# Scratch fills between GpSimd's indirect transfers, and early scores on four banks

## The chip, the core and the metric

The kernel runs as one program on one core of a Trainium2 chip. The core has TensorE (PE in the profile, its weight loads PEld), VectorE (DVE), ScalarE (ACT), GpSimd (POOL), and SyncE (SP), which here only issues transfers. TensorE writes into eight PSUM banks. The metric is the device time of one execution in microseconds (us); lower is better.

## The reference

Sixteen sequences of 256 tokens with 128 channels pass through two layers. Each layer is attention with 16 heads of 8 channels, a residual sum with a layer norm, then a mixture of experts, a second residual sum and norm. Layer 0 is causal and has 8 experts, two of them for each token; layer 1 is not causal and has 15 experts, three for each token, and a shared expert that every token passes through.

```python
x = L0_attn_x                                              # (16, 256, 128)
x = _layernorm(x + _L0_attn_ref(x, w_qkv, w_out))          # softmax(q k^T / sqrt(8)) v, causal
x = _layernorm(x + _L0_ffn_ref(x, ...))                    # top 2 of 8: relu(x w1 + b1) w2 + b2, weighted
x = _layernorm(x + _L1_attn_ref(x, ...))                   # with biases, not causal
x = _layernorm(x + _L1_ffn_ref(x, ...))                    # top 3 of 15: gelu(g) * xh * mult, and the shared expert
```

## The kernel before, in words

**Batches.** One batch is one sequence in one layer: a = 0 to 15 in layer 0, a = 16 to 31 in layer 1. The core is one pipeline in which several batches are under way. For a batch, `load_xT` brings the transposed input, `qk` and `v` project it, `spread_parts` and `stack` bring queries and keys, split into three bf16 parts, through memory into the tile `QK`. `scores` (a, p) is then one of eight steps p, each for two heads: in layer 0 four matmuls that write the causal mask (L1145) and four that add the scores (L1160) into the two PSUM banks of `pair_S`. VectorE's `row_max` (L1377) reads the pair and so frees it. After eight of them `max_neg`, `max_T` (L1169) and a transfer from ScalarE's queue (L1006, `QK<-mrow`) put the row maxima beside the keys; `scores_T` (L1182) makes the transposed scores in `pair_T`, `exp` on ScalarE (L1016) reads that pair, and `weigh_V` (L1201) multiplies with the values. Projection, norm and routing follow.

**Experts.** Routing gives each token a slot in a page of 256 tokens of one expert. GpSimd writes tokens to their slots with indirect transfers (`scatter`, L940, `xs<-X,ypos`: 4 for a batch of layer 0, 6 in layer 1). Beforehand `clear_xs` (SyncE, L779) zeroes the slots. Pages are loaded (`x_load`, `w_load`), computed (`page_T`, `fc1` L1283, `activate`, `fc2` L1295) and stored (`page_store`, L848, `yd<-yb`). GpSimd brings each token's results back (`gather`, L954, `G<-yd,ypos`: 4 or 6 for a batch), VectorE adds them with weights (`combine`, L1582), and a norm follows, whose power of -1/2 is GpSimd's (`inverse_std`, L902; L893 and L896 for the last norm). Layer 0 has two groups of 8 batches with 23 pages each, mixed into the attention. Layer 1 has one group of 16 batches with 62 pages after the attention; its first `x_load` waits for all 96 scatters of the layer, and batch b's gathers wait for the first 3(b + 1) + 14 pages. The shared expert (`shared_fc1` L1306, `shared_fc2` L1318, `shared_add` L1598) fills TensorE around the start of these pages.

**The order.** Nothing is ordered by hand. `plan()` lists every step with its engine, an assumed duration, what it waits for, the bank it takes and frees, and a due time; the due times come from the table `PRM`. `lay_out()` plays a list schedule through: at each point it takes the engine whose next step can begin first, and among the steps that can begin about then the one that is due first. Each engine then issues its steps in that order, one after the other, so a step that waits holds up everything behind it on its engine. Before the change the planner takes a GpSimd transfer for 1.26 us and nothing between two of them.

Of the kernel before, what the change touches and what calls it, by code (L numbers as in the profile page):

```python
# [13 lines left out]
NB = 16  # L14
# [166 lines left out]

def before_pair(a, p):

    m = NH * a + 2 * p - PSLOTS
    return "weigh_V", m // NH, m % NH // BURST
# [14 lines left out]
def shared_y_bank(b):  # L200
# [4 lines left out]
       "period": (54.7, 172.97, 48.69), "first": (41.09, 104.79, 200.21, 48.39),  # L205
       "lag_s": (5.54, 120.23, 66.02, 41.35), "step_s": (4.17, 7.43, 1.54, 9.66),
       "lag_t": (82.1, 39.66, 361.77, 59.25), "step_t": (2.73, 2.32, 4.39, 8.67),
       "lag_o": (16.89, 83.52, 103.33, 109.25), "v": (84.7, 112.54, 96.1, 287.67),
       "lag_r": (48.91, 163.62, 83.83, 193.65), "pre": (69.02, 272.0), "pre_w": (18.27, 12.73), "gap": 42.8,
# [8 lines left out]
       "shift": (-56.55, 13.34, -20.5, -39.47, 29.84, -24.78, -31.68, 60.0, 2.08, 0.29, -13.09, -60.0, -52.6, -59.19, -16.46, -59.75, -47.66, -53.51, -33.1, -2.4, -40.96, 33.59, -39.74, -60.0, -21.98, -47.42, -59.83, -45.0, -58.38, -37.69, 16.95, 32.92),  # L218
       "ld": (8.95, 27.99, 180.81, 0.39, 22.94), "clear": (26.88, 322.48), "comb": 22.86}


def plan():
# [4 lines left out]
    def add(due, on, busy, tail, name, *x, after=(), bank=None, frees=None):  # L227
        steps[(name,) + x] = (due, on, busy * (PRM["pe"] if on == "PE" else 1.0), tail, after, bank, frees)
# [12 lines left out]
    def attention(a, t):  # L241
# [22 lines left out]
        for p in range(NP):  # L264
            add(t, "PE", S, 0.25, "scores", a, p, after=[("stack", a), ("max_T", a - 2)], bank="S0")
            add(t + 0.4, "DVE", (0.98, 1.25)[L], 0.1, "row_max", a, p, after=[("scores", a, p)], frees="S0")
            t += PRM["step_s"][ph]
# [121 lines left out]
    for k in range(len(FILL_STEPS)):  # L389
        add(PRM["clear"][0] + PRM["clear"][1] * k, "SP", 0.5, 3.5, "clear_xs", k, after=[("stack", 1 + k // 2)])  # L390
# [19 lines left out]
ENGINES = ("PE", "DVE", "ACT", "POOL", "SP")  # L410
TILING = {"scores": 1, "scores_T": 1, "weigh_V": 2}
SWITCH = 0.1


def lay_out(steps):
# [19 lines left out]
    engine_free = {on: 0.0 for on in can_go}  # L435
    bank_free = {k: 0.0 for k in BANKS}
    finish, order, tiling = {}, [], 0
    while len(order) < len(steps):
        best = None
        for on, queue in can_go.items():  # L440
            begins = {}
            for key, ready in queue.items():
                bank = steps[key][5]
                if turn[series(key)] == key and (bank is None or bank_free[bank] is not None):
                    begins[key] = max(ready, engine_free[on], bank_free[bank] if bank else 0.0)
# [9 lines left out]
        turn[series(key)] = next(turns[series(key)], None)  # L455
        order.append((at, key))
# [38 lines left out]
def build(nc, x_in, xT_in, cols_in, rows_in, bmat_in, wqk_in, wvo_in, w0_in, w1_in, w2_in, b2_in, sw1_in, out):  # L495
    ctx = ExitStack()
    with ctx:
# [67 lines left out]
        zeros = sb("zeros", [D, T])  # L565
        bvb = sb("bvb", [D, D])
# [133 lines left out]
        out_stored = signal("out_stored")  # L700

# [162 lines left out]
        def _(pool):  # L864
# [9 lines left out]
            for i in range(NQK):  # L874
                for lane in range(2):
                    at = lane * HALF + HALF // 2
                    pool.memset(QK[at:at + HALF // 2, i, 1, :, :].bitcast(F32), TWO_ONES).then_inc(cleared.sem, 1)

# [48 lines left out]

            def scatter(a, blk, k):
# [14 lines left out]
            def gather(q, blk, k):  # L943
# [7 lines left out]
                elif L == 1:  # L951
# [7 lines left out]
                      "route_diff": route_diff, "route_pos_mul": route_pos_mul, "scatter": scatter, "gather": gather})  # L959
# [136 lines left out]
        def _(pe):  # L1096
# [52 lines left out]
            def scores(a, p):  # L1149
                banks = free("S0"), free("S1")  # L1150
# [12 lines left out]
                held["S0"] = held["S1"] = maxed.sem, maxed.at(a, p + 1)  # L1163
# [172 lines left out]
        def _(dve):  # L1336
# [34 lines left out]
            def row_max(a, p):  # L1371
# [4 lines left out]
                S = pair["S"][:, :].rearrange("p (r c) -> p r c", r=2)[:, :, 0:n * w].rearrange("p r (a c) -> p r a c", a=n)  # L1376
# [305 lines left out]
```

## Time and profile before

| | |
|---|---|
| median of 3 runs | 942.56 us (941.63 to 944.31) |
| the profiled execution, its own time | 945.59 us |
| its span in the trace | 943.3 us |
| PE busy | 763.2 us (81%) |
| DVE busy | 658.8 us (70%) |
| ACT busy | 499.9 us (53%) |
| POOL busy | 429.9 us (46%) |

Busy shares are means over stages with different limits. The program has five: a start of about 60 us, in which the first batches have nothing to overlap with; layer 0's attention; a long middle in which layer 0's experts run beside attention; the rest of layer 1's attention, to about 728 us; then layer 1's experts, and from about 897 us only the gathers, sums and norms of the last batches. What bounds a stage is read from the chain of waits and from the windows of that stage.

### The profile page before, as it was taken

What the parts mean: (1) busy time and instruction counts of PE and PEld (TensorE: products, weight loads), DVE (VectorE), ACT (ScalarE), POOL (GpSimd) and SP (SyncE); (2) the same over time, 40 slices, a digit from 0 to 9 for tenths busy, and PEclk for the clock granted to TensorE, in tenths of its full rate; (3) what the DMA queues carried; (4) which work ended last, traced back from release to release, by engine and by line L of the source; (5) the groups of instructions that cost most, each with busy time, mean ns of one, the idle gap of its engine ahead of it and who ended that gap; (6) DMA issues with size and microseconds to landing.
All of it is one profiled execution on the core that took longest, in us unless ns stands there. A gap on an engine that the chain in (4) does not pass through costs nothing.

```text
span 943.3 us, 23097 instructions
## 1 busy us (share of the span) xinstructions
PE 763.2 (81%) x7666; PEld 521.8 (55%) x7666; DVE 658.8 (70%) x1916; ACT 499.9 (53%) x971; POOL 429.9 (46%) x654
## 2 busy tenths in 40 slices
PE   4578878878899998888998898878878699899910
PEld 2346655545677665545675564444434597788710
DVE  1558868555477887878886788889884444578853
ACT  2136646534466676756675767578555344344400
POOL 4001423322013664663446575551677600777774
PEclk9999989877999999978999999899886889999965
DMA  5976676765856573546586564334213179898722
GB/s 118 199 209 157 179 207 161 170 168 129 210 147 203 135 166 70 125 99 177 157 210 172 138 155 110 80 70 88 52 52 108 39 217 287 267 287 252 208 82 69
DMA packets 118772, 144.51 MB, mean 153 GB/s; under 512 B 13155, under 2 KB 92673, under 8 KB 118657
## 3 DMA queue, kind: packets, MB, share of 16 engines
q1 hardware_dynamic: 106689, 121.27, 49.3%
q0 software_dynamic: 10240, 20.99, 8.2%
q8 instruction: 64, 1.05, 0.5%
q10 hardware_dynamic: 1728, 0.79, 0.4%
q14 instruction: 51, 0.42, 0.1%
HBM read 89.78 MB, written 54.41 MB: 153 GB/s over the span
## 4 chain that ended last, share of the span: by engine, by line
PE 40%; DMA 15%; DVE 14%; issue 11%; POOL 8%; ACT 5%; SPq 3%; ACTq 1%; POOLq 0%; DVEq 0%
PE bank_O L1201 8%; DMA G<-yd,ypos 6%; DVE mp L1377 6%; PE bank_N L1295 4%; PE pair_S L1160 4%; ACT P L1016 4%; PE pair_T L1182 4%; DMA xT<-xT_in 4%; POOL G L954 4%; PE bank_FH L1283 3%; POOL xs L940 3%; PE bank_M L1122 2%; PE pair_S L1145 2%; PE pair_T L1145 2%; DVE X L1582 2%
## 5 line engine op out<-in xcount | busy, mean ns | idle before, releaser
L1377 DVE TENSOR_REDUCE mp<-pair_S 128x6 f32<-128x768 f32 (+1 forms) x256 | 278.4, 1088 | 93.4 <-PE pair_S L1160 89.9
L1016 ACT ACTIVATE P<-pair_T 128x768 f32<-128x768 f32 (+1 forms) x256 | 234.5, 916 | 97.8 <-PE pair_T L1182 71.8
L954 POOL DMA_INDIRECT G<-yd,ypos x160 | 155.5, 972 | 104.5 <-DMA yd<-yb 56.4
L940 POOL DMA_INDIRECT xs<-X,ypos x160 | 158.5, 991 | 82.9 <-issue 41.8
L1201 PE MATMUL bank_O<-P,V 128*18 128x256 f32 (+1 forms) x2048 | 132.0, 407 | 3.6 <-ACT P L1016 3.6
L1182 PE MATMUL pair_T<-QK 51*128 51x256 bf16 (+1 forms) x1024 | 99.8, 272 | 21.4 <-ACT P L1016 20.9
L1160 PE MATMUL pair_S<-QK 48*128 48x256 bf16 (+1 forms) x1024 | 101.8, 278 | 16.5 <-DVE mp L1377 16.3
L1201 PEld LDWEIGHTS bank_O<-P,V 128*18 128x18 f32 x2048 | 60.0, 109 | 57.5 <-issue 33.6
L899 POOL TENSOR_TENSOR rstd<-mv,half 128x2 f32<-128x2 f32 x48 | 10.1, 211 | 177.6 <-DVE mv L1426 177.2
L1582 DVE SCALAR_TENSOR_TENSOR X<-G,wk,X 128x128 f32<-128x128 f32 x160 | 57.5, 360 | 38.2 <-DMA G<-yd,ypos 34.7
L1182 PEld LDWEIGHTS pair_T<-QK 51*128 51x128 bf16 x1024 | 48.7, 99 | 41.7 <-ACT P L1016 30.6
L1145 PE MATMUL pair_S<-bmat 64*128 64x256 bf16 (+1 forms) x512 | 48.1, 267 | 28.7 <-DVE mp L1377 21.3
L1160 PEld LDWEIGHTS pair_S<-QK 48*128 48x128 bf16 x1024 | 41.2, 101 | 44.5 <-DVE mp L1377 27.1
L1122 PE MATMUL bank_M<-xT,wqk 128*128 128x256 f32 x128 | 44.0, 475 | 19.8 <-DMA xT<-xT_in 15.1
L1295 PE MATMUL bank_N<-W,hT 128*128 128x128 f32 x368 | 53.9, 291 | 3.3 <-DVE X L1410 3.1
L1295 PEld LDWEIGHTS bank_N<-W,hT 128*128 128x128 f32 x368 | 47.5, 199 | 11.3 <-issue 5.9
L1051 ACT ACTIVATE X<-X,rstd 128x128 f32<-128x128 f32 x96 | 41.9, 486 | 20.9 <-POOL rstd L904 20.5
L1023 ACT ACTIVATE OT<-bank_O 128x256 f32<-128x256 f32 x64 | 24.4, 381 | 52.9 <-PE bank_O L1201 52.2
L1145 PE MATMUL pair_T<-bmat 64*128 64x128 bf16 (+1 forms) x512 | 46.4, 259 | 7.2 <-ACT P L1016 5.5
L1283 PE MATMUL bank_FH<-xpT,W 128*128 128x256 f32 x184 | 51.9, 406 | 0.0
L1145 PEld LDWEIGHTS pair_S<-bmat 64*128 64x128 bf16 x512 | 18.4, 98 | 50.8 <-DVE mp L1377 32.7
L1068 ACT ACTIVATE hT<-bank_FH,W 128x256 f32<-128x256 f32 x92 | 38.6, 473 | 13.4 <-PE bank_FH L1283 12.9
(169 smaller groups left out, 1401.2 us busy)
## 6 DMA issues: line engine op xcount, KB each, us to landing
QK<-wtab SPq DMA_DIRECT2D x62, 257.0 KB, 4.0
W<-w_in SPq DMA_DIRECT2D x46, 321.0 KB, 4.7
yd<-yb SPq DMA_DIRECT2D x53, 256.0 KB, 4.1
stk<-parts SPq DMA_DIRECT2D x32, 384.0 KB
QK<-stk SPq DMA_DIRECT2D x64, 192.0 KB
xs<-zeros SPq DMA_DIRECT2D x19, 512.0 KB, 6.2
xp<-xs SPq DMA_DIRECT2D x33, 256.0 KB, 4.1
QK<-stk SPq DMA_DIRECT2D x64, 128.0 KB
```

What stands on the lines that cost most here:

```text
L940: pool.indirect_dma_start(xs[g % 2][0:reach(a) * PAGE], bass.IndirectOffsetOnAxis(ypos[L][:, 2 * b + blk, k:k + 1], 0), X[:, 2 * b + blk, ...
L954: pool.indirect_dma_start(G[i][:, blk, k, :], None, yd[g][0:reach(q) * PAGE], bass.IndirectOffsetOnAxis(ypos[L][:, 2 * b + blk, k:k + 1], 0))\
L1016: act.activation(P[:, i:i + 2, 0:n], pair["T"][:, :].rearrange("p (h c) -> p h c", h=2)[:, :, 0:n], ACT.Exp, scale=SCALE)\
L1122: m = pe.matmul(M[:, side * T:(side + 1) * T], wqk[:, L, side * D:(side + 1) * D], xT[:, a % 2, :])
L1145: pe.matmul(diagonal(banks[lane])[:, :, at:at + n], pick[i][rows, :], m[rows, :].unsqueeze(1).broadcast_to((HALF, 2, n)), start=(i == 0), ...
L1160: m = pe.matmul(banks[lane][:, o:o + n], QK[rows, a % NQK, 0, p, qb * D:(qb + 1) * D], QK[rows, a % NQK, 1, p, 0:n], start=(a >= NB), stop ...
L1182: m = pe.matmul(banks[lane][:, o:o + n], QK[rows, a % NQK, 1, p, kb * D:(kb + 1) * D], QK[rows, a % NQK, 0, p, T - n:T], start=(a >= NB), ...
L1201: m = pe.matmul(O[32 * j:32 * j + VW, q:T], w, x, start=(kb == 0 and lane == 0), stop=(kb == 1 and lane == 1), skip_group_check=True)
L1283: m = pe.matmul(H[:, c * T:(c + 1) * T], w_of(n)[:, c * D:(c + 1) * D], xpT[:, n % RT, :])
L1295: m = pe.matmul(Y[:, blk * D:(blk + 1) * D], hT[:, n % RH, c, blk * D:(blk + 1) * D], w[:, W_2[L] + c * D:W_2[L] + (c + 1) * D], start=(c ...
L1377: dve.tensor_reduce(mp[:, a % 2, 0:n, :, 0, p].rearrange("p a r -> p r a"), S, AX.X, ALU.max, negate=True)\
L1582: dve.scalar_tensor_tensor(out=t, in0=G[i][:, blk, k, :], scalar=wk[L][:, b, blk, k:k + 1], in1=t, op0=ALU.mult, op1=ALU.add).then_inc(sig ...
```

## The change

Five edits come together.

1. **Pauses on GpSimd.** A new step `pause(n, us)` fills part of a scratch tile `idle` (128 x 1536 words) with zeros. The planner keeps `since`, the GpSimd work since the last indirect transfer, and `running`, how many transfers ran without enough work between them. Before the third of such a run it puts a pause that makes `since` up to 1.2 us for a scatter and for a layer 0 gather, and to 0.6 us for a layer 1 gather. A pause waits for the pause before it. The resulting program has 109 of them.
2. **Early scores on both pairs.** For the batches 0 and 1, steps with odd p use `pair_T` instead of `pair_S`, in `scores`, in `row_max` and in the planner.
3. **Later clearing.** `clear_xs` k may start after `stack` 2 + k // 2 instead of 1 + k // 2.
4. GpSimd waits once at the start until its own clearing of `QK` is done.
5. **A new table `PRM`.** All due times change, so the order of nearly all steps does.

```diff
+def scores_pair(a, p):
+    return "T" if a < 2 and p % 2 else "S"
...
-       "period": (54.7, 172.97, 48.69), "first": (41.09, 104.79, 200.21, 48.39),
+       "period": (60.46, 170.98, 47.0), "first": (40.17, 34.56, 70.66, 0.0),
...
-            add(t, "PE", S, 0.25, "scores", a, p, after=[("stack", a), ("max_T", a - 2)], bank="S0")
+            add(t, "PE", S, 0.25, "scores", a, p, after=[("stack", a), ("max_T", a - 2)], bank=scores_pair(a, p) + "0")
...
-        add(PRM["clear"][0] + PRM["clear"][1] * k, "SP", 0.5, 3.5, "clear_xs", k, after=[("stack", 1 + k // 2)])
+        add(PRM["clear"][0] + PRM["clear"][1] * k, "SP", 0.5, 3.5, "clear_xs", k, after=[("stack", 2 + k // 2)])
...
+PAUSES = {"scatter": (1.2, 1.2), "gather": (1.2, 0.6)}
+RUN = 2
...
+                    pause = max(0.0, pause_before(key) - since) if running == RUN else 0.0
+                    begins[key] = max(ready, engine_free[on] + pause, bank_free[bank] if bank else 0.0)
...
+        if on == "POOL":
+            if not pause_before(key):
+                since += busy
+            else:
+                if running == RUN and pause_before(key) > since:
+                    order.append((at, ("pause", pauses, round(pause_before(key) - since, 2))))
+                    pauses += 1
+                running = running + 1 if running < RUN and since < pause_before(key) else 1
+                since = 0.0
...
+            def pause(n, us):
+                if n:
+                    pool.wait_ge(paused.sem, n)
+                pool.memset(idle[:, 0:int(200 * max(us - 0.1, 0.0)) * 6 + 6], 0.0).then_inc(paused.sem, 1)
...
             def scores(a, p):
-                banks = free("S0"), free("S1")
+                k = scores_pair(a, p)
+                banks = free(k + "0"), free(k + "1")
```

What stands on GpSimd where the last scatters end and the gathers of layer 1 begin, before (`eqr` belongs to the routing of batch 31, `xs<-X` are scatters, `G<-yd` gathers, `rstd` the power for a norm):

```order
L924 TENSOR_TENSOR eqr<-eq,rk 128x90
L940 DMA xs<-X,ypos 15872x128 x6
L954 DMA G<-yd,ypos 128x128 x39
L893 TENSOR_TENSOR rstd<-rstd,half 128x2x2
L954 DMA G<-yd,ypos 128x128 x12
```

and with the change:

```order
L952 TENSOR_TENSOR eqr<-eq,rk 128x90
L959 MEMSET idle 128x486
L973 DMA xs<-X,ypos 15872x128 x2
L959 MEMSET idle 128x1320
L973 DMA xs<-X,ypos 15872x128 x2
L959 MEMSET idle 128x1320
L973 DMA xs<-X,ypos 15872x128 x2
L959 MEMSET idle 128x606
L987 DMA G<-yd,ypos 128x128 x2
```

The six scatters and the 96 gathers, which stood in rows of 6, 39 and 12, now stand in twos with a fill between; in the gathers there are 40 fills of 606 words, and a power stands in place of a fill elsewhere.

GpSimd's last rows, before:

```order
L954 DMA G<-yd,ypos 128x128 x12
L893 TENSOR_TENSOR rstd<-rstd,half 128x2x2
L954 DMA G<-yd,ypos 128x128 x9
L893 TENSOR_TENSOR rstd<-rstd,half 128x2x2 x2
L896 TENSOR_TENSOR rstd<-rstd,half 128x2 x2
```

and with the change:

```order
L921 TENSOR_TENSOR rstd<-rstd,half 128x2x2
L987 DMA G<-yd,ypos 128x128 x2
L959 MEMSET idle 128x606
L987 DMA G<-yd,ypos 128x128 x2
L959 MEMSET idle 128x606
L987 DMA G<-yd,ypos 128x128 x2
L924 TENSOR_TENSOR rstd<-rstd,half 128x2
L987 DMA G<-yd,ypos 128x128 x2
L924 TENSOR_TENSOR rstd<-rstd,half 128x2
```

Three of the four powers that stood behind the last gather now stand among the gathers, so that eight stand there instead of five.

TensorE's first scores, before (each step is two rows of masks from `bmat` and two of scores from `QK`; `bank_M<-xT,wqk` is the `qk` of a later batch):

```order
L1145 MATMUL pair_S<-bmat 128x2x128 x2
L1145 MATMUL pair_S<-bmat 128x2x64 x2
L1160 MATMUL pair_S<-QK 128x128 x2
L1160 MATMUL pair_S<-QK 128x256 x2
L1122 MATMUL bank_M<-xT,wqk 128x256 x2
L1145 MATMUL pair_S<-bmat 128x2x128 x2
```

and with the change:

```order
L1178 MATMUL pair_S<-bmat 128x2x128 x2
L1178 MATMUL pair_S<-bmat 128x2x64 x2
L1194 MATMUL pair_S<-QK 128x128 x2
L1194 MATMUL pair_S<-QK 128x256 x2
L1178 MATMUL pair_T<-bmat 128x2x128 x2
L1178 MATMUL pair_T<-bmat 128x2x64 x2
L1194 MATMUL pair_T<-QK 128x128 x2
L1194 MATMUL pair_T<-QK 128x256 x2
L1155 MATMUL bank_M<-xT,wqk 128x256 x2
```

Two steps in a row no longer share a pair. Before the first `max_T` stand 12 steps and two later `qk` instead of 9 steps and two; between it and the first `scores_T` stand five steps and one `qk`.

## Rows read from the trace of the kernel before

**Rows 1.** The page, section 4: the chain that ended last, by engine.

```profile
PE 40%; DMA 15%; DVE 14%; issue 11%; POOL 8%; ACT 5%; SPq 3%; ACTq 1%; POOLq 0%; DVEq 0%
```

**Rows 2.** Windows: length, then busy us of PE, PEld, DVE, ACT, POOL; PEclk, DMA.

```profile
21.00:61.00 40.00, 26.93 (x226) 14.75 (x229) 21.86 (x30) 8.37 (x13) 0.00 (x0) 1.00 0.89 221
...
728.00:754.00 26.00, 18.90 (x93) 15.28 (x85) 9.93 (x41) 11.35 (x21) 17.61 (x23) 0.83 0.13 43
...
...
897.00:929.60 32.60, 2.86 (x18) 2.17 (x16) 16.66 (x59) 0.95 (x2) 25.48 (x27) 0.61 0.28 81
```

**Rows 3.** POOL's groups from 803 to 930 us: count, busy, mean; idle before, releasers.

```profile
L954 POOL DMA_INDIRECT G<-yd,ypos x96 | 92.2, 961 | 79.2 <-DMA yd<-yb 51.8 <-issue 22.0 <-DVE X L1582 5.2
```

**Rows 4.** Timeline of POOL in the gathers: start, us, instruction, idle before it.

```profile
803.51 0.99 POOL L954 DMA_INDIRECT G<-yd,ypos  x1 [50.86 <-DMA yd<-yb]
...
851.38 0.94 POOL L954 DMA_INDIRECT G<-yd,ypos  x1 [0.30 <-issue]
852.34 1.14 POOL L893 TENSOR_TENSOR rstd<-rstd,half 128x4 f32<-128x4 f32 x1
853.67 1.01 POOL L954 DMA_INDIRECT G<-yd,ypos  x1 [0.19 <-issue]
...
928.58 1.01 POOL L954 DMA_INDIRECT G<-yd,ypos  x1 [0.31 <-issue]
929.61 2.03 POOL L893 TENSOR_TENSOR rstd<-rstd,half 128x4 f32<-128x4 f32 x2
```

**Rows 5.** Timeline of PE and DVE, two early scores steps.

```profile
25.87 0.50 PE L1145 MATMUL pair_S<-bmat 64*128 64x256 bf16 x4 [1.15 <-DVE mp L1377]
26.14 0.55 PE L1160 MATMUL pair_S<-QK 48*128 48x128 bf16 x4
...
26.73 0.96 DVE L1377 TENSOR_REDUCE mp<-pair_S 128x6 f32<-128x768 f32 x1 [0.41 <-PE pair_S L1160]
...
27.84 0.50 PE L1145 MATMUL pair_S<-bmat 64*128 64x256 bf16 x4 [1.14 <-DVE mp L1377]
```

**Rows 6.** The chain of waits in the start.

```profile
21.15 0.50 PE pair_S L1145 x4
...
21.97 2.00 PE bank_M L1122 x4
...
41.21 0.35 PE bank_M L1169 x2
...
43.36 7.60 DMA QK<-mrow
51.00 0.50 PE pair_T L1145 x4
...
94.18 1.06 PE bank_M L1122 x4
```

**Rows 7.** The chain of waits from 100 to 260 us, shares by line.

```profile
by line: DMA xT<-xT_in 20.7%; PE bank_O L1201 10.0%; issue 7.3%; PE bank_M L1122 5.8%; DMA stk<-parts 5.1%; ACT P L1016 4.9%; PE pair_T L1145 4.4%; SPq L760 3.3%; PE pair_T L1182 3.1%; PE pair_S L1145 2.8%; DVE mp L1377 2.5%; POOL xs L940 2
```

**Rows 8.** POOL's busy time in layer 1's attention.

```profile
446.00:744.00 298.00, 171.51 (x274) 0.91 0.44 113
```

**Rows 9.** POOL's fills of the tile V at the start: ns min/median/max, form.

```profile
L869 POOL MEMSET V<- x3: 594/594/594, 1.1 to 2.5; 128x594 f32 x3
```

**Rows 10.** The chain of waits near the end: start, us, what.

```profile
921.03 2.48 DMA G<-yd,ypos
```

**Rows 11.** Timeline of DVE behind the last gather.

```profile
930.70 1.62 DVE L1437 TENSOR_SCALAR X<-X,mv,rstd 128x128 f32<-128x128 f32 x6 [1.16 <-POOL rstd L893]
...
932.24 1.12 DVE L1582 SCALAR_TENSOR_TENSOR X<-G,wk,X 128x128 f32<-128x128 f32 x3
```

**Rows 12.** Timeline of POOL, the first of the last six scatters.

```profile
745.32 1.01 POOL L940 DMA_INDIRECT xs<-X,ypos  x1 [1.15 <-DVE ypos L1529]
```

**Rows 13.** The chain of waits behind them, the landing of the last.

```profile
751.69 2.25 DMA xs<-X,ypos
```

**Rows 14.** The instructions of the clearing, line L779: ns min/median/max.

```profile
L779 SPq DMA_DIRECT2D xs<-zeros x22: 519/654/6804, 30.2 to 210.4; - x22
```

More of the change, by code:

```diff
@@ L204 @@
 PRM = {"l_stack": 6.92, "l_max": (8.35, 7.31), "l_x": (1.9, 4.76), "l_w": (8.38, 3.27), "l_y": (4.27, 2.1),
[L205 to L209 removed]
[8 rows of a table removed]
[L218 to L219 removed]
+       "period": (60.46, 170.98, 47.0), "first": (40.17, 34.56, 70.66, 0.0),
+       "lag_s": (117.54, 184.12, 188.11, 110.49), "step_s": (9.91, 1.67, 0.0, 5.33),
+       "lag_t": (49.28, 148.28, 358.5, 209.95), "step_t": (3.17, 0.53, 0.0, 0.0),
+       "lag_o": (6.74, 23.57, 144.64, 32.95), "v": (335.68, 257.82, 31.1, 86.76),
+       "lag_r": (22.12, 0.0, 46.74, 132.06), "pre": (42.78, 252.05), "pre_w": (73.1, 23.21), "gap": 19.4,
[8 rows of a table added]
+       "shift": (-38.19, -42.26, -51.83, -44.31, -26.52, -59.52, -24.3, 5.02, 2.46, -28.81, -23.86, -20.74, -30.48, 40.3, -6.84, -41.71, 15.21, -27.29, 31.55, -38.07, -22.69, 6.55, 48.32, 53.82, -37.27, -12.35, -37.47, 52.21, -48.65, -34.5, -60.0, 37.37),
+       "ld": (18.07, 10.68, 152.19, 2.46, 29.96), "clear": (0.32, 218.27), "comb": 56.84}
 def plan():
@@ L264, in attention @@
         for p in range(NP):
-            add(t, "PE", S, 0.25, "scores", a, p, after=[("stack", a), ("max_T", a - 2)], bank="S0")
-            add(t + 0.4, "DVE", (0.98, 1.25)[L], 0.1, "row_max", a, p, after=[("scores", a, p)], frees="S0")
+            add(t, "PE", S, 0.25, "scores", a, p, after=[("stack", a), ("max_T", a - 2)], bank=scores_pair(a, p) + "0")
+            add(t + 0.4, "DVE", (0.98, 1.25)[L], 0.1, "row_max", a, p, after=[("scores", a, p)], frees=scores_pair(a, p) + "0")
             t += PRM["step_s"][ph]
@@ L410, with pause_before @@
 ENGINES = ("PE", "DVE", "ACT", "POOL", "SP")
+PAUSES = {"scatter": (1.2, 1.2), "gather": (1.2, 0.6)}
+RUN = 2
 TILING = {"scores": 1, "scores_T": 1, "weigh_V": 2}
 SWITCH = 0.1
+def pause_before(key):
+    if key[0] not in PAUSES:
+        return 0.0
+    return PAUSES[key[0]][key[1] // NB]
 def lay_out(steps):
@@ L435, in lay_out @@
     engine_free = {on: 0.0 for on in can_go}
+    since, running, pauses = 9.0, 0, 0
     bank_free = {k: 0.0 for k in BANKS}
     finish, order, tiling = {}, [], 0
-    while len(order) < len(steps):
+    while len(finish) < len(steps):
         best = None
@@ L565, in build @@
         zeros = sb("zeros", [D, T])
+        idle = sb("idle", [D, 6 * T])
         bvb = sb("bvb", [D, D])
@@ L700, in build @@
         out_stored = signal("out_stored")
+        paused = signal("paused")
         def last_norm(k, q):
@@ L958, in _ @@
             run_plan({"residual_bias": residual_bias, "inverse_std": inverse_std,
-                      "route_diff": route_diff, "route_pos_mul": route_pos_mul, "scatter": scatter, "gather": gather})
+                      "route_diff": route_diff, "route_pos_mul": route_pos_mul, "scatter": scatter, "gather": gather, "pause": pause})
         @block.scalar
@@ L1375, in row_max @@
                 n, w = (3, D) if a < NB else (2, T)
-                S = pair["S"][:, :].rearrange("p (r c) -> p r c", r=2)[:, :, 0:n * w].rearrange("p r (a c) -> p r a c", a=n)
+                S = pair[scores_pair(a, p)][:, :].rearrange("p (r c) -> p r c", r=2)[:, :, 0:n * w].rearrange("p r (a c) -> p r a c", a=n)
                 dve.tensor_reduce(mp[:, a % 2, 0:n, :, 0, p].rearrange("p a r -> p r a"), S, AX.X, ALU.max, negate=True)\
```

4 lines of the change are left out of this document (2 added, 2 removed), and 16 rows, old and new, of the table PRM.

## The prediction

> **What bounds the kernel now.** I read the chain of waits first [rows 1]. TensorE holds 40% of it, but GpSimd, busy less than half of the time, holds 8%. The windows by stage say where [rows 2]: from 897 us TensorE has almost nothing left (2.9 us in 32.6) while GpSimd is still busy for 25.5 of 32.6, and the run ends 13.7 us behind its last gather. So the last stage is GpSimd's. The groups of that stage [rows 3] and the timeline [rows 4] show how: from 803.51 us, when the store of the 17th page ends a wait of 50.9 us, 96 gathers run to 929.6 with no gap over 0.31 us. Each takes 0.96 us, and about 0.30 us passes before the next, put down to "issue": no transfer or engine is waited for. The stage is 126.1 us long because 96 gathers and five powers take that long. Anything that GpSimd does more in it lengthens the run by its full size. That is the stage to watch, since the change puts 40 fills there.
>
> The other stages look different. In the start [rows 2, 5, 6] TensorE and VectorE take turns on one pair of banks. In layer 0's attention the chain goes through transfers [rows 7], and GpSimd is on it only in places. In layer 1's attention GpSimd is busy 171.5 us of 298 [rows 8], with the rest of the time as slack.
>
> **The gathers' pauses.** A fill of 594 words took 594 ns [rows 9], so one of 606 words takes an estimated 0.61 us. What it costs between two gathers is read from the power that already stands between two of them [rows 4]: the gathers begin at 851.38 and 853.67, 2.29 us apart, where 1.25 us is usual; the operation of 1.14 us added 1.04, since the gap of 0.30 falls to 0.19, and the gather behind it took 1.01 instead of 0.95. So a fill adds its own time less 0.04: 0.57 us. Bounds are 0.50, if the gather behind it keeps 0.95, and 0.66, if the fill's wait on the semaphore of the fill before costs a tenth. The first of the 40 stands before the first gather, where GpSimd waits for a store anyhow, and is free. The other 39 cost 39 x 0.57 = **22.2 us** (19.5 to 25.7). Nothing hides them: the order of the pages on TensorE up to the 17th is the same as before, and it is that page's store that lets the gathers begin.
>
> Three powers move from behind the last gather to between gathers, each 1.04 us as above: **+3.1 us**. In return the last sum no longer waits. Before, the last gather began at 928.58; one that began at 921.03 had landed after 2.48 us [rows 10], so its data was there at about 931.1, while VectorE, busy with norms that the late powers had released, began the last sum at 932.24 [rows 11]: **-1.2 us**.
>
> The Trainium skill (SBUF — State Buffer, section Who interferes with whom) says that a VectorE instruction in a mode that uses two ports and a GpSimd instruction exclude each other, and names tensor_scalar as one that can enter such a mode. The norms of this stage are tensor_scalar, so by that rule the fills and the norms would hold each other up. Six norms ran beside two powers at 930.7 in 1.62 us, which shows no such wait [rows 11, 4]. A fill writes without reading, though, and no row has one beside a norm: with 32 norms of 0.27 us (1.62 / 6) at stake, at most 32 x 0.27 = 8.6 us would come on top. I take none of it and let it widen the range upward.
>
> **The last scatters.** Layer 1's pages begin when the last scatter has landed, and the chain goes that way [rows 12, 13]: six scatters from 745.32, and the last takes 2.25 us to land, at 753.94; TensorE is busy for only 18.9 of the 26 us up to there [rows 2]. Among those six scatters stand fills of 486, 1320 and 1320 words. The first falls into the 1.15 us in which GpSimd waits for VectorE's `ypos` [rows 12] and is free. The others cost an estimated 1.32 - 0.04 by the size of the fill on the rate of rows 5, 1.28 each: **+2.6 us**.
>
> **The start.** A step of the early scores takes 1.97 us (25.87 to 27.84) [rows 5]: masks and scores on TensorE about 0.85, row maxima 0.96, one after the other on one pair, with TensorE waiting 1.15. With two pairs the step takes the longer of the two, some 1.0 us. From the first score to the first `max_T` 20.1 us passed (21.15 to 41.21) [rows 6]. Now TensorE has twelve steps of 0.85 and two `qk` of 2.0 in front of it, 14.2 us if nothing waits; VectorE has ten row maxima of 0.96 and, for the splitting of a later batch, some three instructions at that window's mean of 0.73 (21.86 / 30), about 12. So the maxima leave some 5 to 6 us sooner. Their transfer took 7.60 us [rows 6] while the transfer engines were 89% busy [rows 2]; a clearing and part of the loads move behind it, which may give some of it back. The next work on TensorE, five steps and a `qk`, fits under that transfer, and it is work done early: at the first `scores_T` the program stands three steps further, some 3 us. So 5.5 and 3, less 0.5 for the loads, give **-8 us**; the upper bound, -5, has the loads give 3.5 back. The lower, -14, is for the clock: `qk` takes 2.00 us at 21.97 and 1.06 at 94.18 [rows 6], so the start runs at 1.2 GHz, and if a denser TensorE is granted 2.4 GHz earlier, 12 of the 26.93 us that TensorE is busy there [rows 2] at half their time would give 6 more; the rows don't show that it would be granted.
>
> **The middle, 61 to 728 us.** Here the new order and the 67 other pauses act, and no row prices an order. The pauses add work to GpSimd, about 44 us in layer 1's attention (40 fills, mostly of 1320 words), beside 171.5 us busy in 298 [rows 8] and some 0.3 us of issue for each transfer. That still fits, but each pause delays what stands behind it in GpSimd's queue: the powers, for which the norms on ScalarE wait, the routing steps, for which VectorE and the scatters wait. Against that, the order has been laid out knowing the pauses, and the five loads of xT that hold 20.7% of the chain from 100 to 260 us, 33 us [rows 7], leave room: the new order puts a few more steps between a `v` and the `qk` that follows its buffer. I take **0**, between -15 and +12.
>
> **Sum.** 22.2 + 3.1 - 1.2 + 2.6 - 8 + 0 = +18.7 us. The terms are read from the profiled execution (945.59 us, span 943.3), 3.0 us over the median of the runs; they are differences, so I put them on the median: 942.6 + 18.7 = **961 us**, 2.0% slower.
>
> **Rivals.**
>
> *The pauses free the transfer queues (faster).* SyncE's clearing instructions take 0.65 us in the middle of their spread but up to 6.80 [rows 14], and the chain from 100 to 260 us has a SyncE issue of 3.3% and xT loads of 33 us [rows 7]; over the whole run SyncE's issue is 3%, 28 us [rows 1]. If runs of scatters are what blocks SyncE, scatters in twos and later clearing would give this back. The Trainium skill (DMA: Bandwidth & Descriptors, section Queues, rings and completion order) has each transfer engine go round the queues a packet at a time, so that a run of indirect transfers would take turns from SyncE's; by it the pauses help there. Against it: all clearings lie between 30.2 and 210.4 us [rows 14], where a batch has only four scatters, and their own number stays. From 18.7 it takes more than 21.5 us to come out faster; all of SyncE's 28 us gives 961 - 28 = 933. A third to two thirds of it gives 942 to 952. I give 0.16 to at least 16 us back, of which 0.10 is faster.
>
> *The pauses in the gathers are hidden.* If the gathers could begin some 25 us sooner, before page 17 or with TensorE's pages further ahead, the tail would be TensorE's and the run would gain the start alone: 942.6 - 8 = 935. For it speaks only that due times changed; against it that the page order up to the 17th page did not. 0.06.
>
> *GpSimd becomes the bound in layer 1's attention (slower still).* If a third of the 67 pauses of the middle, some 70 us, ends up on the chain, +23: about 984. It decides where a power or a routing step waits behind scatters on TensorE's account. 0.12.
>
> **How the numbers follow.** The forecast itself, 950 to 973, has 0.66: the gathers' price is sure, the middle is not. Faster by over 0.3%, which is about what can be told from no change here (under 939.7): 0.10 + 0.06 + 0.01 = 0.17. Within 0.3% (939.7 to 945.4): 0.05. Slower: 0.78. The range from 938 to 976 leaves out the two faster cases, less what they have above 938 (0.10 remains), and most of the last rival (0.10).
>
> **What would show it.** In the profile after: gathers in pairs 1.25 us apart, with about 1.8 us from the second to the next pair; the time from first to last gather at about 150 us instead of 126; the first `max_T` near 35 us and the first `scores_T` near 43; the last scatter landed within 13 us of 753.94 - 8 + 2.6 = 748.5, and 11 us behind the start of the first of its six, instead of 8.6 (745.32 to 751.69 + 2.25) [rows 12, 13]. The forecast is wrong if it has landed before 735 us, or if the time between first and last gather stays near 126 us.

## The result, and the profile after

The changed kernel takes 991.9 us (median of ten runs, 985.2 to 996.9), the kernel before beside it 943.4. The ratio is 1.0509 (95% interval 1.0468 to 1.0549): 5% slower, where 961 us was forecast with a range up to 976. The profiled execution took 988.25 us, its span is 986.2, 42.9 more than before.

The chain of waits of the changed kernel by engine, to be held against [rows 1]:

```profile
PE 38%; DVE 16%; DMA 13%; POOL 12%; issue 12%; ACT 4%; SPq 3%; ACTq 1%; POOLq 1%; DVEq 0%
```

GpSimd went from 8% of 943 us to 12% of 986, about 75 to 118 us, and SyncE's issue kept its 3%. To see where the time went, both runs are cut at the same places of the program: where `weigh_V` of batch 15 ends, of batch 23, of batch 31. Columns are the window, its length, busy us (instructions) of PE, PEld, DVE, ACT and POOL, the granted clock, the share and the rate of the transfer engines. Before:

```profile
0.00:388.10 388.10, 320.69 (x3952) 218.52 (x3952) 256.62 (x688) 201.36 (x394) 119.96 (x218) 0.94 0.67 163
388.10:583.40 195.30, 174.23 (x1624) 109.37 (x1626) 157.28 (x441) 131.42 (x254) 112.72 (x178) 0.92 0.61 154
583.40:728.50 145.10, 115.40 (x1201) 59.92 (x1197) 116.51 (x375) 94.89 (x158) 79.02 (x133) 0.86 0.30 73
728.50:943.30 214.80, 152.89 (x900) 134.03 (x897) 128.37 (x413) 72.21 (x165) 118.20 (x128) 0.87 0.61 188
```

The changed kernel, cut at the same four places:

```profile
0.00:371.50 371.50, 307.98 (x3889) 207.03 (x3889) 245.08 (x681) 197.17 (x382) 137.97 (x227) 0.93 0.67 166
371.50:586.90 215.40, 186.22 (x1673) 113.38 (x1672) 162.55 (x447) 136.10 (x266) 137.77 (x205) 0.88 0.57 140
586.90:749.90 163.00, 132.58 (x1214) 66.73 (x1210) 119.03 (x376) 96.07 (x158) 107.46 (x161) 0.78 0.32 77
749.90:986.20 236.30, 154.39 (x900) 131.39 (x897) 130.59 (x413) 71.93 (x165) 147.15 (x171) 0.83 0.57 170
```

The four differences are -16.6, +20.1, +17.9 and +21.5 us. The last is the tail that the forecast was built on. The second and third, 38 us, lie in the middle, to which it gave 0. The first looks like a gain, but is partly work put off: TensorE did 63 fewer matmuls there (3889 instead of 3952) and 62 more in the next two windows. In the third, the columns to compare are PE's busy time and its clock: 1.1% more instructions took 17 us longer, at a granted clock of 0.78 instead of 0.86.

The gathers look as forecast. GpSimd's timeline in the changed kernel (start, us, instruction, idle before it), the first gathers and the last, against [rows 4]:

```profile
824.29 1.00 POOL L987 DMA_INDIRECT G<-yd,ypos  x1 [46.84 <-DMA yd<-yb]
825.59 0.96 POOL L987 DMA_INDIRECT G<-yd,ypos  x1 [0.30 <-issue]
826.55 0.63 POOL L959 MEMSET idle<- 128x606 f32 x1
827.34 0.95 POOL L987 DMA_INDIRECT G<-yd,ypos  x1 [0.17 <-issue]
828.60 0.96 POOL L987 DMA_INDIRECT G<-yd,ypos  x1 [0.30 <-issue]
...
972.46 1.07 POOL L987 DMA_INDIRECT G<-yd,ypos  x1 [0.30 <-DVE X L1616]
```

Two gathers with a fill between begin 1.75 us apart (825.59 and 827.34), without one 1.26: a fill of 0.63 adds about 0.50, since the gap shrinks from 0.30 to 0.17. From the first gather to the last 148.2 us pass instead of 125.1. The last six scatters, against [rows 12, 13], first the timeline of GpSimd and then the chain:

```profile
767.32 1.04 POOL L973 DMA_INDIRECT xs<-X,ypos  x1 [0.71 <-issue]
...
769.62 1.21 POOL L959 MEMSET idle<- 128x1320 f32 x1
...
```

```profile
775.88 2.25 DMA xs<-X,ypos
```

From the first scatter to the landing of the last 10.8 us pass (767.32 to 778.13) instead of 8.6; but the landing itself is 24.2 us later than before (753.94), where the forecast had it 5 us earlier.

### The profile page after: what moved, and what is told of

Its sections match the earlier page's. It is cut to its first block, busy times and chain, and to the rows that moved or that the text cites. A ratio compares the mean times of both kernels' runs of the same rounds, so it can differ in the third digit from the quotient of the medians.

```text
span 986.2 us, 23207 instructions
## 1 busy us (share of the span) xinstructions
PE 781.2 (79%) x7666; PEld 518.5 (53%) x7666; DVE 657.3 (67%) x1916; ACT 501.3 (51%) x971; POOL 530.4 (54%) x763
## 4 chain that ended last, share of the span: by engine, by line
PE 38%; DVE 16%; DMA 13%; POOL 12%; issue 12%; ACT 4%; SPq 3%; ACTq 1%; POOLq 1%; DVEq 0%
DMA G<-yd,ypos 9%; PE bank_O L1235 8%; DVE mp L1411 6%; POOL xs L973 4%; PE bank_FH L1317 3%; PE pair_S L1194 3%; POOL G L987 3%; PE bank_N L1329 3%; PE pair_T L1216 3%; PE bank_M L1155 3%; ACT P L1049 2%; POOL idle L959 2%; DVE X L1616 2%; PE pair_S L1178 2%; DMA QK<-stk 2%
## 5 line engine op out<-in xcount | busy, mean ns | idle before, releaser
L1411 DVE TENSOR_REDUCE mp<-pair_S 128x4 f32<-128x1024 f32 (+1 forms) x248 | 270.5, 1091 | 92.5 <-PE pair_S L1194 87.3
L973 POOL DMA_INDIRECT xs<-X,ypos x160 | 160.5, 1003 | 70.2 <-issue 39.7
L1235 PE MATMUL bank_O<-P,V 128*18 128x256 f32 (+1 forms) x2048 | 139.1, 423 | 3.1 <-ACT P L1049 3.0
L1194 PE MATMUL pair_S<-QK 48*128 48x256 bf16 (+1 forms) x992 | 98.8, 277 | 30.1 <-DVE mp L1411 29.3
L959 POOL MEMSET idle<- 128x1320 f32 (+5 forms) x109 | 97.8, 897 | 0.1
L1194 PEld LDWEIGHTS pair_S<-QK 48*128 48x128 bf16 x992 | 38.5, 99 | 61.9 <-DVE mp L1411 41.1
L1178 PE MATMUL pair_S<-bmat 64*128 64x256 bf16 x480 | 43.4, 259 | 21.1 <-DVE mp L1411 13.6
L1178 PE MATMUL pair_T<-bmat 64*128 64x128 bf16 (+1 forms) x544 | 48.5, 256 | 13.9 <-ACT P L1049 11.4
L952 POOL TENSOR_TENSOR eqr<-eq,rk 128x32 f32<-128x32 bf16 (+1 forms) x32 | 11.1, 347 | 78.1 <-DVE ends L1540 77.9
L1329 PEld LDWEIGHTS bank_N<-W,hT 128*128 128x128 f32 x368 | 45.8, 194 | 10.8 <-issue 4.5
```

What stands on the lines that cost most here:

```text
L959: pool.memset(idle[:, 0:int(200 * max(us - 0.1, 0.0)) * 6 + 6], 0.0).then_inc(paused.sem, 1)
L973: pool.indirect_dma_start(xs[g % 2][0:reach(a) * PAGE], bass.IndirectOffsetOnAxis(ypos[L][:, 2 * b + blk, k:k + 1], 0), X[:, 2 * b + blk, ...
L1178: pe.matmul(diagonal(banks[lane])[:, :, at:at + n], pick[i][rows, :], m[rows, :].unsqueeze(1).broadcast_to((HALF, 2, n)), start=(i == 0), ...
L1194: m = pe.matmul(banks[lane][:, o:o + n], QK[rows, a % NQK, 0, p, qb * D:(qb + 1) * D], QK[rows, a % NQK, 1, p, 0:n], start=(a >= NB), stop ...
L1235: m = pe.matmul(O[32 * j:32 * j + VW, q:T], w, x, start=(kb == 0 and lane == 0), stop=(kb == 1 and lane == 1), skip_group_check=True)
L1329: m = pe.matmul(Y[:, blk * D:(blk + 1) * D], hT[:, n % RH, c, blk * D:(blk + 1) * D], w[:, W_2[L] + c * D:W_2[L] + (c + 1) * D], start=(c ...
```

## The experiments

Two theories stood at the start. A: the fills cost the 38 us of the middle. B: the new order costs them. A third was formed on the way, C: in the third window the order costs them by way of TensorE's clock.

**The fills taken out, the order kept.**

```diff
-PLAN = plan()
+PLAN = [step for step in plan() if step[0] != "pause"]
```

> The changed kernel with its order word for word, but none of the 109 fills issued. Where the two traces part (by the end of weigh_V of the batches): the changed one is 8.3 us ahead at batch 2 and 16.6 at batch 15, then 3.5 behind at batch 23, 21.4 behind at batch 31 and 42.9 at the end; so 38 us are lost in batches 15 to 31 and 21.5 behind them. Theory A, the fills cost the 38 us: without them both losses go, 992 - 38 - 22 = 932 us, under the kernel before. Theory B, the new order costs the 38 us: only the tail's fills come back, 992 - 22 = 970 us. Between them: a part each.

Measured: 962.4 us, ratio to before 1.0196 (1.0088 to 1.0303). So the 109 fills cost 29.5 us by the medians, and the order alone costs some 19; by the intervals each is known to some 10 us. The windows of this kernel, cut at the same places:

```profile
0.00:369.90 369.90, 310.81 (x3889) 208.19 (x3889) 245.18 (x681) 197.06 (x382) 118.16 (x208) 0.92 0.67 166
369.90:573.80 203.90, 184.38 (x1674) 112.35 (x1672) 161.55 (x447) 136.45 (x266) 112.08 (x181) 0.91 0.63 148
573.80:736.90 163.10, 131.56 (x1218) 66.98 (x1214) 118.84 (x377) 95.94 (x158) 86.98 (x142) 0.78 0.32 77
736.90:960.20 223.30, 153.64 (x898) 131.09 (x897) 129.64 (x413) 72.11 (x165) 116.03 (x125) 0.84 0.60 180
```

Neither theory holds alone. In the first window the order is 18.2 us ahead (369.9 against 388.1), in part by work put off. In the second the fills cost 11.5 us (215.4 less 203.9) and the order 8.6 (203.9 against 195.3). In the third the fills cost nothing: 163.1 without, 163.0 with them, so the 18 us over the kernel before are the order's. In the last they cost 13.0, and the order 8.5 (223.3 against 214.8). Each figure is from one profiled run, and windows with the same steps differ between such runs: the second took 195.3 us in the kernel before and 201.3 and 196.1 in the two runs of four banks alone, the third 145.1, 144.9 and 147.5. So the split of the second window is rough; that of the third is clear of this.

**The old order, with fills.** The same rule puts 125 fills into the order of the kernel before, without the planner counting them; all other edits are undone.

```diff
-                    begins[key] = max(ready, engine_free[on] + pause, bank_free[bank] if bank else 0.0)
+                    begins[key] = max(ready, engine_free[on], bank_free[bank] if bank else 0.0)
```

> The kernel before with its order word for word, and fills put in by the same rule (125 of them, since the old order has more transfers in a row). Theory A (fills cost 38 us in the middle and 22 in the tail): 943 + 60 = about 1003 us, a little more for 125 instead of 109. Theory B (order): 943 + 22 to 27, 965 to 970 us.

Measured: 1019.6 us, ratio 1.0806 (1.0671 to 1.0942), over both expectations. Its windows:

```profile
0.00:401.40 401.40, 325.79 (x3951) 220.15 (x3951) 256.93 (x688) 201.96 (x394) 146.21 (x241) 0.93 0.64 158
401.40:619.70 218.30, 181.61 (x1628) 113.45 (x1626) 158.63 (x441) 131.39 (x254) 148.00 (x208) 0.89 0.56 138
619.70:775.00 155.30, 124.07 (x1197) 63.55 (x1197) 116.72 (x374) 95.46 (x158) 101.35 (x152) 0.79 0.28 68
775.00:1018.30 243.30, 160.08 (x897) 139.51 (x897) 129.79 (x414) 72.44 (x165) 156.99 (x181) 0.82 0.55 167
```

In an order that wasn't laid out for them the fills cost time everywhere: 13.3, 23.0, 10.2 and 28.5 us, 75 in all. In the third window the clock fell here too, from 0.86 to 0.79, although the order is the old one.

**Fills left out by kind.** Three kernels are the changed one without the 40 fills between layer 1's gathers, without the 49 before scatters, and without the 20 before layer 0's gathers; all else is kept (the diff shows the condition of the first).

```diff
+        if step[0] == "pause":
+            name, x = next(s for s in steps[i + 1:] if s[0] in ops)
+            if name == "gather" and x[0] >= NB:
+                continue
```

> The changed kernel without the 40 fills between the gathers of layer 1, the other 69 kept. If those gathers bound the tail and a fill costs 0.57 us each: 992 - 22 = 970 us. If TensorE's pages or the landing of gathers bound the tail now: 980 or more.

> The changed kernel without the 49 fills that stand before scatters, the other 60 kept. All fills together cost 29.5 us (992 against 962), those between layer 1's gathers 8.5 (992 against 983); 21 us are left for these 49 and the 20 before layer 0's gathers. If the scatters' fills make them, since scatters share GpSimd's queue with the routing and the powers: 972 to 976 us. If the 20 before the gathers do: 985 or more.

> The changed kernel without the 20 fills that stand before gathers of layer 0. These gathers bring the input of layer 1's attention, and the chain of the changed kernel from 480 to 590 us has 18.2% in them. If their fills hold layer 1 up: 976 to 980 us. If the scatters' fills make the 21 us: 988 or more.

Measured: 983.4 us (1.0409, 1.0304 to 1.0514), 977.9 (1.0311, 1.0232 to 1.0391) and 981.2 (1.0356, 1.0276 to 1.0436). By the medians that is 8.5, 14.0 and 10.7 us for the three kinds, 33 in sum where all together cost 29.5; by the ratios, each to the kernel before beside it, it is 9, 19 and 14. Each of these is known to some 10 us, so the first is not clear of nothing by the times alone. No kind makes it alone; which is the dearest per fill isn't shown.

One place shows how they act. Two pieces of the chain of waits, of the changed kernel and of the one without fills, from a power (L930) to the same sum and row maxima of VectorE:

```profile
495.25 0.69 POOL rstd L930
...
499.19 1.22 POOL idle L959
...
503.46 1.22 POOL idle L959
...
504.83 1.00 POOL G L987
...
510.38 8.15 DMA G<-yd,ypos
...
519.21 1.23 DVE mp L1411
```

```profile
493.85 0.69 POOL rstd L930
...
501.29 1.00 POOL G L987
...
506.83 3.70 DMA G<-yd,ypos
...
511.21 1.23 DVE mp L1411
```

From the power to the first gather 9.58 us instead of 7.44: the two fills, less what the gaps give back. But from there to the row maxima 14.38 instead of 9.92, since the gather that VectorE waits for takes 8.15 us to land instead of 3.70. The fills are 2.4 us, the delay is 6.6. Why this landing was slower wasn't tried apart; one place doesn't settle it.

The gathers' 40 fills, 22 us by the forecast, cost 8.5. The traces say the same: without these 40 the time from the first gather to the last goes from 148.2 to 139.2 us, without any fills to 138.5, and not to the 125.1 of before. The kernel without any fills shows what stands in their place. GpSimd's timeline there, the five waits over 0.5 us among its 96 gathers:

```profile
826.59 0.94 POOL L987 DMA_INDIRECT G<-yd,ypos  x1 [3.52 <-DMA yd<-yb]
...
848.95 1.04 POOL L921 TENSOR_TENSOR rstd<-rstd,half 128x4 f32<-128x4 f32 x1 [1.41 <-DVE rstd L1463]
...
867.72 1.04 POOL L921 TENSOR_TENSOR rstd<-rstd,half 128x4 f32<-128x4 f32 x1 [2.61 <-DVE rstd L1463]
...
885.52 1.04 POOL L921 TENSOR_TENSOR rstd<-rstd,half 128x4 f32<-128x4 f32 x1 [1.65 <-DVE rstd L1463]
...
903.43 1.04 POOL L921 TENSOR_TENSOR rstd<-rstd,half 128x4 f32<-128x4 f32 x1 [1.64 <-DVE rstd L1463]
```

One of them is for a page's store (3.52). In the other four (7.3 us) a power stands so close behind its batch's last gather that GpSimd waits for the landing, the sum and the statistics, and holds the next gathers up. With fills in between that time was passed anyway. So in this order the fills partly fill waits that the order itself had made.

**The old order behind the last `weigh_V`.** The changed order without fills, but the steps of all engines behind that point sorted as in the kernel before.

```diff
+    last = max(i for i, step in enumerate(steps) if step[0] == "weigh_V")
+    return steps[:last + 1] + sorted(steps[last + 1:], key=lambda step: old[step])
...
```

> The changed order without fills (962 us), but the steps behind the last weigh_V of all engines in the order of the kernel before. There the 96 gathers took 138.5 us from the first to the last, five times waiting for a page's store, 10.8 us in sum, against 125.1 and no wait before the change. If the new order of pages and shared expert makes these waits: none are left, the gathers take 125 to 127 us, the run 950 to 955. If what comes before makes them: 962.

Measured: 953.7 us, ratio 1.0064 (1.0026 to 1.0102). The last two windows of this kernel:

```profile
577.30:740.30 163.00, 133.25 (x1214) 67.17 (x1212) 118.88 (x377) 95.94 (x158) 86.07 (x141) 0.77 0.32 76
740.30:954.20 213.90, 152.54 (x899) 133.23 (x897) 128.31 (x413) 72.22 (x165) 116.33 (x126) 0.86 0.63 189
```

The tail is back at 213.9 us (214.8 before the change), and what is left over the kernel before lies in the third window. (The expectation put all five waits down to page stores. The rows above show that only one was; the result stands, since the old order places the powers later.)

**TensorE kept busy in the third window.** Ahead of steps of `scores` and `scores_T` between the last page of layer 0 and the shared expert, one more matmul writes 256 columns of constants into a bank that nobody reads then. Nothing else changes. The four kernels are the changed order without fills (113 added matmuls), the kernel before (120), and the changed order without fills and with the old tail (113, then 49).

```diff
+            def keep():
+                F = free("FH")
+                for i in range(1):
+                    pe.matmul(F[:, 0:T], bmat[:, 0:D], bmat[:, 0:T], start=True, stop=True, skip_group_check=True)
```

> The changed order without fills (962 us), and one more matmul (256 columns of the constant tile into bank FH, which nobody reads there) ahead of each of 113 steps of scores and scores_T between the last page of layer 0 and the shared expert, to keep TensorE busy where it waits. In that stretch (batches 24 to 31) the clock stood at half for 73.0 us of 163.1 against 39.6 of 145.1 before the change, and TensorE was busy for 131.5 instead of 115.4 us. Theory C, the clock makes that difference: the time at half falls under 40 us, the stretch to 140 to 150, the run to 945 to 950 us. Theory D, the order's waits make it and the clock only follows: the clock rises, the stretch stays at 160 or more, 962 us or more. If the added matmuls don't lift the clock, they cost up to 113 x 0.2 = 23 us.

> The kernel before with the same added matmuls ahead of 120 steps. Theory C: the 39.6 us at half clock shrink and the stretch goes from 145 to 132 to 140, the run to 930 to 940 us. Theory D: 943 us or more.

> The changed order without fills, the old order behind the last weigh_V (953.7 us so far), and one added matmul ahead of each of the 113 steps of scores and scores_T between the last page of layer 0 and the shared expert. If the clock makes the late stretch long: it goes from 163 to about 153, and the whole run to 944. If the clock only follows the waits: 954 or more.

> As the other, but with the added matmul only ahead of scores, 49 instead of 113. If the clock matters and fewer matmuls still hold it: the stretch at 150 or less, the run at 941 to 944, since the matmuls' own cost halves too. If they are too few to hold it: near 954.

Measured: 961.3 us (1.0189, 1.0119 to 1.0258), 953.0 (1.0025, 0.9970 to 1.0079), 948.9 (1.0061, 1.0025 to 1.0098) and 958.0 (1.0131, 1.0065 to 1.0197). The third window of the four, in this order:

```profile
579.10:732.50 153.40, 133.16 (x1325) 65.21 (x1325) 117.41 (x375) 96.96 (x158) 87.08 (x142) 0.92 0.34 82
```

```profile
586.70:739.60 152.90, 135.53 (x1307) 64.92 (x1307) 117.33 (x375) 95.70 (x157) 78.42 (x132) 0.88 0.28 69
```

```profile
578.80:732.80 154.00, 133.09 (x1326) 65.14 (x1325) 117.47 (x375) 96.98 (x158) 86.03 (x141) 0.92 0.33 81
```

```profile
576.80:742.60 165.80, 138.64 (x1262) 69.14 (x1262) 118.54 (x377) 96.24 (x158) 85.81 (x141) 0.79 0.31 75
```

With 113 matmuls more, TensorE was busy about as long as without them (133.2 against 131.6 us), at a clock of 0.92 instead of 0.78, and the window went from 163.1 to 153.4; with the old tail, where the steps of this window are the same, from 163.0 to 154.0. With 49 instead of 113 the clock stayed at 0.79 and the window at 165.8. So theory C holds for some 10 us of this window in the changed order. In the kernel before it failed: the added matmuls lifted the clock only from 0.86 to 0.88, and the window went from 145.1 to 152.9 us, where 132 to 140 was expected. With the added matmuls the two orders take the same time here, where they were 18 us apart.

That the clock makes the whole 18 us is not shown, and one pair of runs speaks against it. The two runs of four banks alone (below) issue the steps of the kernel before in this window:

```profile
585.10:730.00 144.90, 114.70 (x1197) 60.02 (x1195) 116.48 (x375) 94.77 (x157) 79.49 (x133) 0.86 0.30 73
```

```profile
578.00:725.50 147.50, 121.21 (x1201) 62.24 (x1197) 116.27 (x375) 95.31 (x158) 79.23 (x133) 0.81 0.30 72
```

At 0.81 TensorE was busy for 6.5 us more, and the window was only 2.6 longer. The changed order's window, at 0.78, is 18 longer. So in the old order most of what the lower clock cost TensorE was hidden; why the new order hides it less, or what else it waits for, stays open.

Nor does the whole run confirm theory C. The medians with and without the added matmuls are 961.3 and 962.4. The profiled run had its 10 us taken back by a tail of 226.6 us instead of 223.3 and by first two windows 5.3 longer, though the steps there are the same; in five profiled runs of this order without fills the first two windows took 573.8 to 579.1 us, so this is the spread of single runs. With the old tail the medians went from 953.7 to 948.9, but those are of different sets of runs, and the ratios, each to the kernel before beside it, are the same (1.0064 and 1.0061, each known to 0.4%). The expected gain is 1%.

**Table and planner.** First the changed kernel with the due times of the kernel before, the fills planned; then the new due times with no fills planned or run.

```diff
-PRM = { ... }                                         # the new table
+PRM = { ... }                                         # that of the kernel before
```

```diff
-PAUSES = {"scatter": (1.2, 1.2), "gather": (1.2, 0.6)}
+PAUSES = {}
```

> The changed kernel with the table of due times of the kernel before: fills, their planning, four banks and later clearing as in the change, 123 fills. The old order with fills put in behind the planner's back took 1020 us; the changed kernel takes 992. If knowing the fills lets the planner hide them, with the due times as they were: under 1000, near 992. If only the new table hides them: 1010 to 1020.

> The changed kernel planned and run without fills: new table, four banks, later clearing. Its order is not that of the changed kernel, since the planner no longer counts the fills. If the new due times are worse than the old for this kernel whatever the planner knows: 955 to 965, as the changed order without fills (962). If only the room left for fills costs that: 935 to 945, as before.

Measured: 1038.7 us (1.1028, 1.0936 to 1.1121) and 987.9 (1.0461, 1.0396 to 1.0526). Both were expected lower. That the planner knows of the fills was worth nothing by itself: with the old table, and with the four banks and later clearing that this run also has, it made an order that is worse than the fills put in blindly (1019.6). And the new table without fills is 25 us slower than its own order with the fills merely not issued (962.4). In these runs a table of due times was good only with the steps that it came with.

**Four banks alone.** The kernel before in its own order, with odd steps of the first two batches on `pair_T`; run twice.

```diff
-                banks = free("S0"), free("S1")
+                k = scores_pair(a, p)
+                banks = free(k + "0"), free(k + "1")
...
```

> The kernel before, its order word for word, with the early scores of batches 0 and 1 on both pairs, nothing else. If TensorE and VectorE waiting for one another sets the start: the first max_T some 5 us earlier, and 938 us. If the transfers of the start or the fixed order set it, or a gain there is lost again later: 943 us.

> The kernel before with the early scores on both pairs once more, in more rounds, since 0.9963 (0.9923 to 1.0003) doesn't tell a gain from none. The first max_T came 3.9 us sooner there and the first scores_T 3.8. If that lasts to the end: 0.996. If it is lost behind batch 15, where the profile showed it lost: 1.000.

Measured: 941.8 us (0.9963, 0.9923 to 1.0003) and 945.1 (1.0021, 0.9981 to 1.0061): no difference. TensorE's timeline in the start of the first of these runs, the first `max_T` and the first masks for `scores_T`:

```profile
37.27 0.38 PE L1175 MATMUL bank_M<-bmat,mp 128*48 128x128 bf16 x2 [1.18 <-DVE mp L1395]
...
47.27 0.50 PE L1150 MATMUL pair_T<-bmat 64*128 64x128 bf16 x4 [4.45 <-DVE mp L1383]
```

They stood at 41.21 and 51.00 [rows 6], so 3.9 and 3.7 us are gained there; the end doesn't show it.

No version is shown to be faster than the kernel before.

## Why the prediction was wrong

The forecast had the last scatter land 5.4 us earlier; it landed 24.2 later. From there on the profile is close to the sum: 46.2 us to the first gather instead of 49.6, then +23.1 where 25.3 was forecast, and -1.0 at the end where -1.2 was. So the whole miss lies ahead of that landing.

**The gathers' pauses, +22.2: right against the kernel before, not as a price of the fills.** A fill adds 0.50 us, the lower of the two bounds (0.57 was taken). From the first to the last gather there are 23.1 us more, where 22.2 + 3.1 was forecast and 39 x 0.50 + 3.1 = 22.6 follows from the measured price. But taking the fills out gives back only 9.7 of it: without them the same order takes 138.5 us, since its powers wait (rows above). The step that failed in this term is "nothing hides them". It was drawn from a page order that is the same up to the 17th page. That shows only when the gathers begin; whether they could run without waits behind that needed the places of the powers, and three more of them had been counted at 1.04 us each, with no word on what they wait for. That the sum still comes out is luck in this respect.

**The last scatters, +2.6: right.** 10.8 us instead of 8.6 from the first to the landing. A fill of 1.21 us added 1.07 (1.28 was taken; the rate that it was taken from stands in rows 9, not in rows 5).

**The last sum, -1.2: right.** The run ends 13.7 us behind the start of its last gather (972.46 to 986.16), 14.7 before.

**The start, -8: right in size, wrong in its reason.** At the end of `weigh_V` of batch 2 the changed kernel is 8.3 us ahead. TensorE's timeline of the changed kernel:

```profile
37.03 0.41 PE L1203 MATMUL bank_M<-bmat,mp 128*48 128x128 bf16 x2
...
45.00 0.50 PE L1178 MATMUL pair_T<-bmat 64*128 64x128 bf16 x4
```

The maxima leave 4.2 us sooner (5 to 6 forecast), the first transposed scores begin 6.0 sooner. Four banks alone give 3.7 of this and nothing at the end of the run, so a term read in the start should not have been put into the sum: what is early there has still to get through the middle. (On the clock of the lower bound: rows 2 print 1.00 for 21 to 61 us, though a `qk` takes 2.00 us there and 1.06 later. The trace of the kernel before has no record of the clock ahead of 60.8 us, so this 1.00 shows no level.)

**The middle, 0 between -15 and +12: this is the step that failed.** From 8.3 us ahead at the end of batch 2 the changed kernel goes to 21.4 behind at the end of batch 31, +29.7. Between batch 15 and batch 31 alone 38 us were lost, with the work put off among them, of which 11.4 are the fills' and 26.6 the order's (8.6 and 18.0 in the two windows). The forecast named the fills' way of acting, a power or a routing step that waits behind them, as a rival (a third of 70 us, 984 us, 0.12). The fills did some of this: those before scatters and layer 0's gathers cost 21 to 25 us of the whole run by the medians, of which the windows put 11.4 here. On top came what no term held, the new order's own price, some 19 us over the whole run. The prediction gave the order no price because no row of before has one, and then took zero, as if a new table were as likely to be better as worse. Of the order's 26.6 us 18.0 lie in the third window, where TensorE was busy for 16 us more at a lower clock; why the new order does not hide that stays open. A one-sided bound could have been argued from that table's task, since its due times had to make room for 98 us of fills on GpSimd; no run tests that argument.

**The rivals.** That the pauses free the transfer queues: SyncE's issue kept its 3% of the chain, and its clearing instructions take 0.90 us in the middle of their spread instead of 0.65, and up to 5.46 instead of 6.80 [rows 14] (ns min/median/max):

```profile
L806 SPq DMA_DIRECT2D xs<-zeros x22: 519/898/5459, 38.9 to 231.0; - x22
```

That the gathers' pauses are hidden: about half came true (39 fills of 0.50 us are 19.5, and taking them out gave back 9.7), but through waits that the order had made and not by gathers that begin sooner, and it brought no gain.

**The rule on shared ports.** The Trainium skill (SBUF — State Buffer, section Who interferes with whom) says that a VectorE instruction in a mode with two ports and one of GpSimd exclude each other. The trace neither shows this nor rules it out. The 32 norms behind the gathers, before and after:

```profile
L1437 DVE TENSOR_SCALAR X<-X,mv,rstd 128x128 f32<-128x128 f32 x32 | 9.5, 352 | 2.6 <-POOL rstd L893 2.6
```

```profile
L1471 DVE TENSOR_SCALAR X<-X,mv,rstd 128x128 f32<-128x128 f32 x32 | 11.0, 402 | 10.8 <-POOL rstd L921 6.8 <-POOL rstd L924 4.0
```

Two pairs of norms of VectorE, and the fill of GpSimd that begins inside the first pair:

```profile
851.00 0.99 DVE L1471 TENSOR_SCALAR X<-X,mv,rstd 128x128 f32<-128x128 f32 x2
...
851.91 0.59 DVE L1471 TENSOR_SCALAR X<-X,mv,rstd 128x128 f32<-128x128 f32 x2
```

```profile
851.29 0.62 POOL L959 MEMSET idle<- 128x606 f32 x1
```

The first pair takes 0.99 us and ends just behind the fill, the second 0.59. Two more norms of 0.71 and 0.74 us lie beside gathers, and most others beside fills take their usual 0.34. The fill keeps its 0.62. So the norms were busy for 1.5 us more in all, where 8.6 had widened the range upward; what holds the long ones isn't shown.

**What would have shown it.** The forecast was to be wrong if the last scatter landed before 735 us or the gathers kept their 126. It failed on the side that had no such mark: the landing at 778 instead of 748.5, past the 13 us that were allowed for it, which was among the signs but not among those of being wrong.

## What to carry to other kernels

When a change adds steps and a new table together, split the sum in two, the new steps in the old order and the new order without the new steps. Here the fills cost 76 us in the old order (125 of them), the new order costs 19 without fills, and both together 48: the new table had made the fills cheaper by more than it cost, and still ended 5% behind. A lead in an early stage is worth something only when the instructions done by then are counted too, and a fill in a bound stretch costs its full time only where nothing behind it was waiting anyway.

## What the runs showed of the hardware

- In the changed order the clock made up for added work: 113 more matmuls in one window left TensorE's busy time where it was (131.6 and 133.2 us), with the granted clock at 0.92 of 2.4 GHz on the mean instead of 0.78; 49 did not lift it (0.79), and in the old order it went only from 0.86 to 0.88. Between the two orders, 1.4% more instructions took 14% more busy time in that window (115.4 and 131.6 us).
- The same steps can get a different clock in two runs: 0.86 and 0.81 in the third window of four banks alone, with TensorE busy for 114.7 and 121.2 us and the window 144.9 and 147.5 long.
- The Trainium skill (TensorE: Matmul & The Clock Gate, section HAM oscillation — how this bites in real kernels) prices time at the lower clock at half of its length. The trace agrees. By the mean clocks the window had about 41 us of it before ((1 - 0.86) x 2 x 145.1) and 72 without fills, an estimated 16 us of cost between them (half of 72 less 41); the rows' busy times differ by 16.2. This is what TensorE's busy time costs, not the window.
- A fill between two indirect transfers of GpSimd hides 0.13 us of its time in the gap between them: 0.63 us of fill cost 0.50, and 1.21 cost 1.07.
